# A fifth weight slot and quartered loads in the head, token blocks for the last four tiles

## The diff under test

The head: tiles 0 to 4 are loaded and cleared in four quarters of eight blocks. Tile 4 (`FIFTH`) gets a slot of its own, in the buffers of the layer norm that are unused until then; its mask is loaded before the last four input pieces, and its weights right behind the input. In chunk 0 the products of tiles 0 and 1, then 2, then 3 with the first three pieces of the input come first, then those of all four tiles with the other five pieces; chunk 3 is done as the other chunks are.

The tail: the last four tiles (`DIR`) of phase 2 are not done as units. All four lie in the four slots at once, and each of eight blocks of 128 tokens has 32 products with the token block stationary and 128 columns of each of the four slots moving; four identity products add the residual, one product the low-rank part. The result is token by feature, in one bank. The other seven groups of the block are turned between the products of the block behind it. The moments of a block are the token sums of the other 28 tiles, taken once, with VectorE's sum and ScalarE's sum of squares over the 512 new features.

```diff
+            def load_parts(n):
+                dst = wfifth if n == FIFTH else wt[SLOT[n]]
+                for k in range(QT):
+                    c = slice(k * QW * 128, (k + 1) * QW * 128)
+                    g.dma_start(dst[:, c], w0[n, :, c]).then_inc(s_wq[n][k], 16)
...
             for n in (0, 1):
                 load_mask(n)
-                load_w(0, n)
+                load_parts(n)
...
-            for tc in (1, 2, 3):
+            for tc in (1, 2):
                 for p in range(8):
                     load_x(tc, p)
-            for n in range(GRP, KT):
+            for p in range(4):
+                load_x(3, p)
+            load_mask(FIFTH)
+            for p in range(4, 8):
+                load_x(3, p)
+            load_parts(FIFTH)
+            for n in range(GRP + 1, KT):
                 load_mask(n)
                 load_w(0, n)
...
             for tc in range(NTC):
-                for part in (((0, 1, 2, 3),) if tc < 3 else ((0, 1), (2,), (3,))):
-                    for p in range(8):
-                        if 0 in part:
+                steps = [((0, 1, 2, 3), range(8))]
+                if tc == 0:
+                    steps = [((0, 1), range(3)), ((2,), range(3)),
+                             ((3,), range(3)), ((0, 1, 2, 3), range(3, 8))]
+                for tiles, pieces in steps:
+                    for p in pieces:
+                        if 0 in tiles:
                             t.wait_ge(s_x[tc][p], 16)
...
+                            if tc == 0:
+                                t.wait_ge(s_wm, masked(n, 4 * p // QW))
...
+            for b in range(BLOCKS):
+                tc, o = 2 + b // 4, (b % 4) * 128
+
+                t.wait_ge(s_evict, NUNITS - NB + 1 + b if b < 2
+                          else NUNITS + b - 1)
+                for kt in range(KT):
+                    t.matmul(acc(b)[:, :], xt(tc, kt)[:, o:o + 128],
+                             wtok[:, :, kt * 128:(kt + 1) * 128],
+                             start=(kt == 0), stop=False)
+                    if b == 0 and kt == 16:
+                        token_sums()
+                    if b and kt in TURN_KT:
+                        turn(8 * (b - 1) + TURN_KT.index(kt))
+
+                for j in range(DIR):
+                    t.matmul(acc(b)[:, j * 128:(j + 1) * 128],
+                             xt(tc, KT - DIR + j)[:, o:o + 128], ident[:, :],
+                             start=False, stop=False)
+                t.matmul(acc(b)[:, :], g_t[:, tc * TW + o:tc * TW + o + 128],
+                         wtok[:, :, KT * 128:WT * 128],
+                         start=False, stop=True).then_inc(s_unit, 1)
+            for q_ in range(TURNS):
+                turn(8 * (BLOCKS - 1) + q_)
...
+            def block_evict(b):
+
+                no = NUNITS + 1 + b
+                v.wait_ge(s_unit, no)
+                if b == 0:
+                    v.wait_ge(s_bl, 16)
+                v.tensor_tensor(yb[b % 2], acc(b)[:, :], biasl, ALU.add
+                                ).then_inc(s_evict, 1)
+                v.wait_ge(s_evict, no)
+                step(v.reduce_sum(rs[:, b:b + 1], yb[b % 2], axis=AX))
...
+            for b in range(BLOCKS):
+                block_evict(b)
+                block_moments(b)
+                for q_ in range(1, 8, 2):
+                    finish(8 * b + q_)
```

More of the change, by code:

```diff
@@ L36 @@
 GRP = 4
-LGRP = 5
+DIR = 4
 def make_units():
@@ L49, in make_units @@
     u += [(1, n, tc) for n in range(GRP, KT) for tc in (0, 1)]
-    u += [(2, n, tc) for n in range(KT - LGRP) for tc in (2, 3)]
-    u += [(2, n, tc) for tc in (2, 3, 3) for n in range(KT - LGRP, KT)]
+    u += [(2, n, tc) for n in range(KT - DIR) for tc in (2, 3)]
     return u
@@ L61 @@
 SUM_AT.update({107: KT - 4, 109: KT - 3, 111: KT - 2, 113: KT - 1})
-CLEAR_AT = {4 * n - 2: n for n in range(GRP, KT - GRP)}
+CLEAR_AT = {4 * n - 2: n for n in range(GRP + 1, KT - GRP)}
+CLEAR_AT[12] = GRP
 CLEAR_AT.update({108: KT - 4, 110: KT - 3, 112: KT - 2, 114: KT - 1})
@@ L79, with masked @@
 NUNITS = len(UNITS)
[L80 to L108, removed]
+BLOCKS = 8
+GROUPS = 8 * BLOCKS
+TURNS = 7
+TURN_KT = (3, 5, 7, 9, 11, 13, 25)
 def tile_no(ph, n):
     return ph * KT + n
-LAST_TILE = 3 * KT - 1
-def slot_of(i):
-    return NW if i == LAST_TILE else i % NW
+FIFTH = GRP
+EXTRA = 3 * KT - DIR - 1
+QT = 4
+QW = KT // QT
+SLOT, PREV, LOADS = {}, {}, {}
+for _i in range(3 * KT):
+    if _i in (FIFTH, EXTRA):
+        SLOT[_i] = NW + (_i == FIFTH)
+    elif _i >= 3 * KT - DIR:
+        SLOT[_i] = _i - (3 * KT - DIR)
+    else:
+        SLOT[_i] = (_i - (_i > FIFTH)) % NW
+    _same = [_j for _j in range(_i) if SLOT[_j] == SLOT[_i]]
+    PREV[_i] = _same[-1] if _same else None
+    LOADS[_i] = len([_j for _j in _same if _j > FIFTH]) + 1
+def masked(n, part=QT - 1):
+    return QT * n + part + 1 if n <= FIFTH else QT * (FIFTH + 1) + n - FIFTH
 LAST_OF_TILE = {}
@@ L139, in build_program @@
     bf_ = dram_in("bf", [128, KT])
+    bl = dram_in("bl", [128, DIR * 128])
     wr = dram_in("wr", [128, KT * E])
@@ L164, in build_program @@
         X = sbuf("X", [128, NTC * KT * TW], BF16)
-        wt = [sbuf(f"wt{i}", [128, WT * 128], BF16) for i in range(NW)]
+        wall = sbuf("wt", [128, NW * WT * 128], BF16)
+        wt = [wall[:, i * WT * 128:(i + 1) * WT * 128] for i in range(NW)]
+        wtok = wall[:, :].rearrange("p (i c) -> p i c", c=WT * 128)
         ovA = sbuf("ovA", [128, 4096], BF16)
@@ L179, in build_program @@
         sq = [sbuf(f"sq{i}", [128, TW], F32) for i in range(NSQ)]
-        tmp = sbuf("tmp", [128, 2 * TW], F32)
-        rstd = sbuf("rstd", [128, TW], F32)
-        nmr = sbuf("nmr", [128, TW], F32)
+        ln = sbuf("ln", [128, 4 * TW], F32)
+        tmp = ln[:, 0:2 * TW]
+        rstd = ln[:, 2 * TW:3 * TW]
+        nmr = ln[:, 3 * TW:4 * TW]
+        wfifth = ln[:, :].bitcast(BF16)
         lgT = sbuf("lgT", [128, TW], F32)
@@ L205, in build_program @@
         nmt = sbuf("nmt", [128, 8], F32)
+        ex = sbuf("ex", [128, 8], F32)
+        rs = sbuf("rs", [128, 8], F32)
+        rq = sbuf("rq", [128, 8], F32)
+        tsum = sbuf("tsum", [128, 16], F32)
+        biasl = tmp[:, 0:TW]
+        yb = [tmp[:, TW:2 * TW], lgT[:, :]]
         pm = [psum(f"pm{i}") for i in range(NB)]
@@ L230, in wblk @@
         def wblk(i, kt):
-            if i == LAST_TILE:
-                return lora5 if kt == KT else ovA[:, kt * 128:(kt + 1) * 128]
-            return wt[i % NW][:, kt * 128:(kt + 1) * 128]
-        def fstage(g):
-            tc, k = (2, 2, 0, 3)[g // 16], g % 16
-            o = (tc * KT + 2 * k) * TW
-            return X[:, o:o + 2 * TW].bitcast(F32)
+            if i == EXTRA:
+                return lorax if kt == KT else ovA[:, kt * 128:(kt + 1) * 128]
+            if i == FIFTH:
+                return wfifth[:, kt * 128:(kt + 1) * 128]
+            return wt[SLOT[i]][:, kt * 128:(kt + 1) * 128]
+        NOT_ = 12
+        sums4 = [S[:, j * TW:(j + 1) * TW] for S in (S1, S2) for j in (0, 1)]
+        def fstage(g):
+            r = g % NOT_
+            if r < 4:
+                o = ((r // 2) * KT + KT - DIR + 2 * (r % 2)) * TW
+                return X[:, o:o + 2 * TW].bitcast(F32)
+            if r < 8:
+                return ostg[r - 4]
+            return sums4[r - 8]
         def xpiece(tc, p):
@@ L247, in build_program @@
         s_x = [[sem(f"s_x{tc}_{p}") for p in range(8)] for tc in range(NTC)]
-        s_r = [[sem(f"s_r{tc}_{p}") for p in range(8)] for tc in range(NTC)]
+        s_r = [[sem(f"s_r{tc}_{p}") for p in range(8)] for tc in range(2)]
         s_w = [sem(f"s_w{i}") for i in range(NW + 1)]
+        s_wq = [[sem(f"s_wq{i}_{k}") for k in range(QT)]
+                for i in range(FIFTH + 1)]
         s_mask = [sem(f"s_mask{i}") for i in range(2)]
@@ L286, in build_program, with turn_no, acc @@
         s_nmt = sem("s_nmt")
-        s_ot = [sem(f"s_ot{i}") for i in range(16)]
+        s_ot = [sem(f"s_ot{i}") for i in range(NOT_)]
+        s_bl = sem("s_bl")
+        s_bq = sem("s_bq")
+        s_ts = sem("s_ts")
         s_v = sem("s_v")
         block = st.enter_context(nc.Block())
-        tside = [ph_, pstA, pstB]
-        tall = tside + [pm[1], pm[2], pm[3], pm[0]]
+        tring = [ph_, pstA, pstB, pm[2], pm[3], plog]
+        def turn_no(g):
+            return TURNS * (g // 8) + g % 8
         def tbank(g):
-            return tside[g % 3] if g < GIN else tall[(g - GIN) % 7]
+            if turn_no(g) == TURNS * BLOCKS - 1:
+                return pm[0]
+            return tring[turn_no(g) % 6]
+        def acc(b):
+            return pm[b % 2]
         @block.gpsimd
@@ L319, in load_w @@
                                 ).then_inc(s_w[NW], 16)
[L320 removed]
+                    g.dma_start(lorax, wb[n, :, KT * 128:WT * 128]
                                 ).then_inc(s_w[NW], 16)
                     return
[L323 to L324 removed]
+                if PREV[i] is not None:
```

(188 more changed lines are left out.)

29 lines of the change are left out of this document (8 added, 21 removed).

## The program it belongs to

```python
def reference(data, mask, weight, bias, Wb, bias2, Wr, A, Bm):
    bm = mask.reshape(Nb, 32, Kb, 32).sum(axis=(1, 3)) > 0        # 32x32 blocks
    w = (weight.reshape(Nb, 32, Kb, 32) * bm[:, None, :, None]).reshape(N, K)
    x = layernorm(data + einsum('bsk,nk->bsn', data, w) + bias)   # D = K = N = 4096
    xf = x.reshape(-1, 4096)
    probs = softmax(xf @ Wr.T)                                    # 8 experts
    topk_p, topk_i = top_k(probs, 2)
    wt = scatter(topk_p / sum(topk_p), topk_i)
    h = einsum('ti,eri->ter', xf, A)                              # rank 16
    lora = einsum('ter,te,eor->to', h, wt, Bm) * 2.0
    return layernorm(x + xf @ Wb.T + bias2 + lora)
```

## Baseline

| | before |
|---|---|
| time, median of 3 | 1965.05 us |
| profiled execution | 1965.07 us |
| its span on the slowest core | 1963.5 us |
| TensorE busy with products | 1875.3 us (96%) |
| VectorE busy | 1005.3 us (51%) |
| ScalarE busy | 205.7 us (10%) |
| TensorE on the chain that ended last | 91% |

### Profiler output for the unedited kernel

The page is one execution under the profiler, slowest core; times in us unless marked ns, Lnnn a source line. Parts: engine busy times, 40 slices in busy tenths (PEclk is TensorE's granted clock), DMA queues, the critical chain, the costliest instruction groups (busy, mean ns, idle before and its releaser), DMA issues.

```text
span 1963.5 us, 25888 instructions; the slowest of 8 cores (1955.9 to 1963.5 us)
## 1 busy us (share of the span) xinstructions
PE 1875.3 (96%) x9101; PEld 875.4 (45%) x9101; DVE 1005.3 (51%) x1345; ACT 205.7 (10%) x332; POOL 146.5 (7%) x235
## 2 busy tenths in 40 slices
PE   0698999999999999999999999999999999999996
PEld 0243444444444444444444444444444444444466
DVE  3224555545555455666754876233334666643345
ACT  0001000000000000001101010000001010000023
POOL 1300000000000000003312000000000000000000
PEclk9799999999999999999999999999999999999998
DMA  9999888888888888898847545353446888863438
GB/s 154 174 188 175 130 119 107 111 120 123 112 104 115 124 122 107 125 164 198 168 137 135 105 83 99 72 102 70 99 91 125 194 179 174 184 120 70 87 106 260
DMA packets 125696, 256.73 MB, mean 131 GB/s; under 512 B 18688, under 2 KB 84480, under 8 KB 113152
## 3 DMA queue, kind: packets, MB, share of 16 engines
q0 software_dynamic: 28080, 154.22, 49.0%
q1 hardware_dynamic: 69840, 75.68, 20.2%
q10 hardware_dynamic: 27648, 25.18, 4.1%
HBM read 333.71 MB, written 58.72 MB: 200 GB/s over the span
## 4 chain that ended last, share of the span: by engine, by line
PE 91%; DMA 5%; DVE 2%; issue 1%; another core or an unknown queue 1%; SPq 0%; ACT 0%; POOL 0%; DVEq 0%; POOLq 0%; ACTq 0%
PE pm L600 82%; PE pm L572 3%; DMA ovA<-mask 3%; DMA wt<-w 2%; PE ph L477 1%; PE pm L512 1%; DVE bs L648 1%; DMA ovB<-X 1%; PE plog L483 0%; PE pstB L572 0%; PE pstA L572 0%; PE ph L572 0%; PE plog L572 0%; PE pstA L461 0%
## 5 line engine op out<-in xcount | busy, mean ns | idle before, releaser
L600 PE MATMUL pm<-X,wt 128*128 128x512 bf16 (+1 forms) x7744 | 1675.7, 376 | 7.7 <-DVE wt L663 7.7
L600 PEld LDWEIGHTS pm<-X,wt 128*128 128x128 bf16 x7744 | 756.0, 98 | 896.2 <-issue 16.4
L688 DVE SCALAR_TENSOR_TENSOR stg<-pm,bat,ovB 128x512 bf16<-128x512 f32 x120 | 90.1, 751 | 332.4 <-PE pm L600 266.9
L954 ACT ACTIVATE sq<-stg 128x512 f32<-128x512 bf16 x192 | 120.9, 630 | 1254.6 <-DVE stg L688 877.8
L710 DVE TENSOR_TENSOR S<-S,sq 128x512 f32<-128x512 f32 (+1 forms) x235 | 160.0, 681 | 23.6 <-issue 3.1
L648 DVE TENSOR_REDUCE bs<-ovA 128x2 f32<-128x2048 bf16 x64 | 143.8, 2279 | 31.7 <-DMA ovA<-mask 31.7
L692 DVE SCALAR_TENSOR_TENSOR X<-pm,bft,X 128x512 bf16<-128x512 f32 (+1 forms) x69 | 49.1, 711 | 179.5 <-PE pm L512 178.8
L692 DVE SCALAR_TENSOR_TENSOR stg<-pm,bft,X 128x512 bf16<-128x512 f32 x64 | 47.9, 750 | 172.9 <-PE pm L512 165.3
L703 DVE TENSOR_TENSOR S<-S,stg 128x512 f32<-128x512 f32 x168 | 116.3, 692 | 29.8 <-DVE stg L688 19.4
L572 PE MATMUL pm<-X,wt 128*128 128x512 bf16 x256 | 61.3, 404 | 63.7 <-DMA X<-xk 34.1
L329 POOL DMA_DIRECT2D wt<-wb x63 | 33.8, 536 | 794.1 <-PE pm L512 764.5
(11 more groups left out here) (95 smaller groups left out, 440.8 us busy)
## 6 DMA issues: line engine op xcount, KB each, us to landing
wt<-wb POOLq DMA_DIRECT2D x63, 1056.0 KB, 10.1
ovA<-mask POOLq DMA_DIRECT2D x64, 512.0 KB, 8.6
wt<-w POOLq DMA_DIRECT2D x32, 1024.0 KB, 15.6
X<-xk POOLq DMA_DIRECT2D x32, 512.0 KB, 53.7
ovB<-X SPq DMA_DIRECT2D x512, 32.0 KB, 7.6
rdr<-stg ACTq DMA_DIRECT2D x128, 128.0 KB, 8.8
X<-rdr SPq DMA_DIRECT2D x32, 512.0 KB, 10.3
out<-ovA SPq DMA_DIRECT2D x64, 256.0 KB, 6.2
```

The source lines that it names most:

```text
L600: mm = t.matmul(bank[:, 0:sp.stop - sp.start], wblk(tile_no(ph, n), kt), xt(tc, kt)[:, sp], start=(kt == 0), stop=(ph == 0 and kt == KT - 1))
L688: v.scalar_tensor_tensor(dst, bank, bat[:, n:n + 1], xres[i % NXR], ALU.add, ALU.add).then_inc(s_evict, 1)
L954: sc.activation(sq[i % NSQ][:, 0:sp.stop - sp.start], src, AF.Square).then_inc(s_sq, 1)
```

## On the chip

New time over old: 0.994, so faster.

The changed kernel took 1953.64 us (median; 1952.94 to 1955.81), 0.994 of the time before (95% interval 0.9925 to 0.9955): 11.4 us faster, where 20 us were forecast. A few executions took some per cent longer (one of the kernel before 2199.85 us), with the cores of one die at a lower granted clock where the cores are on record; the ratios and the times compared leave them out, and the first experiment's trace, taken in one of them, is read on a core of the other die.

A forecast was written before the change was run, and what follows sets the result against it. The prediction took TensorE to bound the kernel, busy for 1875.3 of 1963.5 us. From 1965.05 us it took 11.5 us for the head and 8.5 us for the tail, about 1945 us, range 1940 to 1951 us.

The forecast's parts named there:

- the tail, where 8.5 us were forecast: Tail: 8 us less from a shorter end, plus about 0.5 us less of TensorE's stalls.
- the input pieces become the limit of the head: Head: TensorE catches up with the input pieces; last lands about 172 us, fifth tile starts near 175.5 instead of 187.1 us.
- nothing later in the chain takes it back, since TensorE hardly waits anywhere else.: Behind the head: the 11.5 us gained by the fifth tile's earlier start stay gained to the end.
- the 11.5 us by which the forecast moved TensorE forward: Head: the fifth tile starts near 175.5 us instead of 187.1 us, 11.5 us earlier.
- the end behind the last product: Tail, from the last sum's read to the span's end: 13 us instead of 21 us, with eight output groups left, not sixteen.
- 32 small identity products replace eight turns of about equal length: Tail: as many products as before, the identity products taking about as long as the turns they replace.
- half a microsecond of stalls saved: Tail: about 0.5 us of TensorE's stalls goes, besides the 8 us saved at the end.
- gathered columns at half speed: Tail rival: moving operands gathered from four weight slots stream at half speed, 57 us more, near 2002 us; slower: chance 0.05.

The follow-up runs named there:

- the first experiment: Changed kernel with tile 5's mask sum moved from after unit 16 to 13 and its clear from 18 to 16: 1952.84 us, 0.9917 of the kernel before.

## Review

### Why the prediction was right in direction and wrong in size

**The main cause of the outcome.** The change made the kernel 11.4 us faster (1965.05 to 1953.64 us) and not 20 us, mainly because in the head VectorE could not follow: TensorE started the fifth tile 9.6 us earlier, and 4.9 us of that were left eleven units later. TensorE reached the tile behind the fifth one early and waited 4.1 us for its weights to be cleared, although the weights had landed 13 us before the clear ran (194.3 us and 207.4 us). Summing that tile's mask three evictions earlier and clearing it two evictions earlier made the changed kernel 4.9 us faster on the same chip (1954.81 to 1949.95 us). Leaving out the residual rows, the input that each eviction adds, which had held the evictions, made it 5.1 us faster (1949.75 us). The smaller part of the shortfall is the tail, where 8.5 us were forecast: with the new tail and the old head the kernel was about 7 us faster (4 to 10 us), and on the two profiled cores (the slowest before and the slowest after) the tail gave 4.7 us.

**Right: the input pieces become the limit of the head.** The prediction put the last piece at 172 us and the fifth tile's start at 175.5 us instead of 187.1 us. The last piece landed at 172.4 us, and the fifth tile started at 177.5 us. TensorE waited for one of the last four pieces only, the first, for 3.2 us; it did not stand still again before the fifth tile. The 2.0 us between are mostly the clock: after that wait, eight products took about 3.2 us (from 162.9 to 166.1 us) instead of 1.7 us, at a granted clock of 0.50 from 164 to 166 us (1.2 GHz).

**Wrong: "nothing later in the chain takes it back, since TensorE hardly waits anywhere else."** The step counted TensorE's waits before, and those only show that VectorE was in time for the old pace. The old trace shows how little it was ahead. VectorE's clear of the tile behind the fifth one, and its eviction of the fifth tile's last unit, in the kernel before (start us, us, instruction):

```profile
205.72 1.67 DVE L663 TENSOR_SCALAR wt<-wt,q 128x1024 bf16<-128x1024 bf16 x4
217.22 0.75 DVE L688 SCALAR_TENSOR_TENSOR stg<-pm,bat,ovB 128x512 bf16<-128x512 f32 x1 [4.51 <-PE pm L600]
```

The clear ended at 207.4 us and TensorE came to that tile at about 217 us, 10 us later: less than the 11.5 us by which the forecast moved TensorE forward. In the changed kernel TensorE came to it at 205.3 us, but VectorE's clear did not move forward with it: it began at 207.4 us, 1.7 us later than before. There the last input pieces come later (a mask tile is loaded ahead of them), the residual rows of chunk 3 are read only behind the last piece, and the evictions wait for these rows up to 5.5 us each. The mask sum and the clear of the next tile stand behind those evictions in VectorE's program order. From the fifth tile's start to the eviction of unit 27, eleven units on, the same units took 83.2 us after and 78.5 us before. So of the 9.6 us that the fifth tile had gained, 4.9 us were left: 4.1 us went to the wait, and the rest to the slow products behind it, which were nearly matched by those behind the old 6.0 us wait.

The Trainium skill states in "PSUM — Partial Sum Buffer", section "Engine vs sequencer instructions", that "ScalarE/VectorE/GpSimdE queues are strict FIFO". The trace agrees: the clear ran at 207.4 us, right behind the two evictions ahead of it, with its mask at 187.2 us and its weights at 194.3 us long landed.

VectorE also stood 9.3 us at the clears of the fifth tile itself, until its quarters had landed, ahead of the same evictions. That alone cost TensorE nothing: with the residual rows left out VectorE stood there 9.8 us, and behind the head no wait of TensorE was left above 0.3 us.

**Behind VectorE's order lie late residual rows.** With the clear moved forward, no core waited for it, but five of eight cores waited 0.9 to 3.0 us for an eviction whose residual rows were late. In the changed kernel these transfers of 32 KB took from 3.3 to 17.2 us between 165 and 215 us, while the DMA engines were busy for 0.9 to 1.0 of the time. The Trainium skill says in "DMA: Bandwidth & Descriptors", section "Queues, rings and completion order", that each DMA engine takes turns between the queues that have work, packet by packet. A small transfer that shares the engines with bulk loads would then be stretched as it is here; no run separates this from other reasons, so why the rows are late is argued and not shown.

**Right in size: the end behind the last product.** The prediction put it at 13 us instead of 21 us. It is 14.2 us on the slowest core (from 1937.9 to 1952.1 us) and 12.5 us in the median of the cores.

**Wrong: "32 small identity products replace eight turns of about equal length" and half a microsecond of stalls saved.** The turns that went away had stood behind the last sum, where they were already counted in the 21 us, while the identity products (1.8 us) stand in front of it. The stall saved there was larger than forecast, one wait for ScalarE before:

```profile
PE pstB L553 <- ACT X L922: 2.0, 1, 2.0
```

Even so TensorE took 89.0 us from unit 246, the last in front of both tails, to the last product instead of 87.0 us. Four token sums (products of one column) more than before stand in this stretch (0.9 us at 0.22 us each), and the clock costs 1.7 us: after sixteen one-column products in a row, 15 products took 4.77 us instead of 3.2 us. On seven cores of other runs of this tail, whose clock did not fall, the stretch took 87.3 us, and with those sums put between the other products 86.7 us on every core. So on the two profiled cores the tail gave 4.7 us (6.7 us less 2.0 us) and not 8.5 us.

**Not happened: gathered columns at half speed.** The price of that rival was 57 us. The products with columns from four slots ran two in 0.43 us, as the plain ones do (32 in 6.91 us).

**The sum on the two profiled cores.** The head gave 4.9 us, the end behind the last product 6.7 us, and the tail's products took 2.0 us back. One more wait for a clear in the middle, 1.7 us at 875 us in the kernel before, is gone as well; only the slowest core had it, and its cause stays open. That is 11.3 of the 11.4 us between the spans. Against the forecast, the fifth tile started 2.0 us later and 4.7 us of its gain were lost behind it; the end of the tail gave 1.3 us less, and its products took 2.0 us instead of giving 0.5 us. With the residual rows left out no wait behind the head was left, so about 5 us is what VectorE's order and the late rows cost together; how to gain it with the rows still loaded is open.

### What to carry to other kernels

When a change lets the bounding engine reach a place earlier, list what every other engine must have done by then, in its program order, and time that against the new arrival: few waits in the old trace only prove that the others kept the old pace. The slack is there to be read: the time from the end of the other engine's work to its use. When a cost is removed, find whether it stood in front of or behind the point from which the end was counted, or it is counted twice. Small transfers that gate an eviction may do better ahead of bulk loads, or in a time when the queues are not full; no run here tried it.

### What the hardware showed that was not expected

TensorE's granted clock can fall without a gap in its instructions. On the profiled core sixteen f32 products of one column each, about 3.5 us in a row with TensorE shown as busy throughout, were followed by 15 products of 512 columns at 0.318 us each instead of 0.216 us, and the granted clock was 0.84 in the 10 us from there, a mix of the levels 1.2 and 2.4 GHz. With the sums in a row the clock fell on 41 of 48 cores in six traces; with the same products in pairs behind every second wide product it stayed at 1.00 on all eight. What set the seven apart that kept their clock is open.
